# A fourth key tile for VectorE in every second group of attention, and a reordered combining stage

### What is the reference?

```python
def _L0_attn_ref(x, qkv_w, qkv_b, proj_w, proj_b):
    qkv = jnp.einsum('bsd,ed->bse', x, qkv_w) + qkv_b      # 16 heads of 16
    ...
    attn = jax.nn.softmax(jnp.einsum('bhqe,bhke->bhqk', q, k) * scale, axis=-1)
    out = jnp.einsum('bhqk,bhke->bhqe', attn, v)
    ...
    return jnp.einsum('bsd,ed->bse', out, proj_w) + proj_b

def _L0_ffn_ref(x, Wg, W1, W2, W3, Ws1, Ws2, Ws3):
    scores = jax.nn.softmax(xf @ Wg, axis=-1)
    weights, indices = jax.lax.top_k(scores, 4)
    ...                                                    # y: 4 routed experts per token
    z = swiglu(xf, Ws1, Ws2, Ws3)                          # the shared expert
    return (y + z).reshape(B, S, D)

x = x + 0.5 * _L0_ffn_ref(_layernorm(x), ...)
x = x + _L0_attn_ref(_layernorm(x), ...)
x = x + 0.5 * _L0_ffn_ref(_layernorm(x), ...)
```

### Which lines change?

In attention, the odd groups from 3 to 29 (14 groups) take four duets in place of three, with 56 slots in place of 58. They have a slot table and an order of weighings of their own, and so have the group behind each and group 1. In group 0 all diverted scores but the one at slot 12 move to later slots. VectorE fills the second set of values behind group 2, not behind group 0. The copies of the values get one more tile column, so that tile 28 exists plain and scaled by LEAD.

In the combining stage, the transposing of the projection weights moves from ahead of the slots to slot 3, and their scaling on VectorE to behind slot 0. On ScalarE the shared expert's first gates come ahead of the squares of the weights. GpSimd's `pause` memset behind every gather and its wait are gone, and so is the wait for used buffers in the first four tiles.

```diff
@@ combine_project, GpSimd
-                    pool.wait_ge(f_sem("y_used"), (t + 1) * TOPK)
-                    carried(pool, f_sem("seen_pool"))
+                    if t >= AHEAD:
+                        pool.wait_ge(f_sem("y_used"), (t + 1) * TOPK)
                     for k in range(TOPK):
                         ...
-                        if t * TOPK + k >= 1:
-                            pool.wait_ge(f_sem("paused"), t * TOPK + k)
-                        pool.memset(pause[:, 0:P], 0.0).then_inc(f_sem("paused"), 1)
@@ combine_project, TensorE (the loop over ORDER and the product for vb_in become weights())
                 for s in range(SLOTS):
                     ...
                     if s < NT:
                         down(s)
+                    if s == WEIGHTS_AT:      # 3
+                        weights()
@@ combine_project, ScalarE (its copies to wt and pwt move to s == WEIGHTS_AT too)
+                for m in range(HSC):
+                    gated(0, m)
                 act.wait_ge(sem("raw"), 32)
                 for e in range(NE):
                     act.activation(raw_sq, raw[:, e, :], ACT.Square, accum_out=square_sum[:, e:e + 1])
                     ...
-                for m in range(HSC):
-                    gated(0, m)
@@ combine_project, VectorE
+                    if s == 0:
+                        ...
+                        balance_weights(v, own.link, raw, bias, ...)
+                        ...
+                        v.tensor_copy(vwide, ...)
+                    if s == WEIGHTS_AT:
+                        ...
+                        v.tensor_tensor(out_bias[:, :], psV[:, :], out_bias[:, :], ALU.add)
@@ attend
-    KEPT = KT - 3
-    CHUNKS = 2 * KEPT
-    DUETS, DUNITS = 3, 6
-    READS = 2 * DUNITS
+    PLAIN = KT - 3
+    DUETS = [4 if g % 2 == 1 and 1 < g < GROUPS - 1 else 3 for g in range(GROUPS)]
+    KEPT = [KT - n for n in DUETS]
+    CHUNKS = [2 * n for n in KEPT]
+    READS = [4 * n for n in DUETS]
     DIVERTS = (5, 8, 11, 14, 17, 21, 25, 29, 34, 38, 42, 46)
-    LATER_DIVERTS = (12, 14, 16, 18, 20, 23, 26, 30, 34, 38, 42, 46)
+    LATER_DIVERTS = (12, 20, 23, 26, 28, 31, 34, 38, 41, 47, 50, 53)
+    FOUR_DIVERTS = (5, 8, 11, 13, 15, 18, 21, 24, 28, 31, 34, 37, 42, 45, 48, 51)
+    SECOND_DIVERTS = (9, 12, 15, 18, 20, 23, 26, 30, 34, 38, 42, 46)
@@ order
-        at = (14, 22, 30) if g == 0 else (7, 18, 29)
+        at = (14, 22, 30) if g == 0 else (7, 15, 23, 31) if DUETS[g] == 4 else \
+            (9, 19, 29) if g == 1 or DUETS[g - 1] == 4 else (7, 18, 29)
@@ diverts
-        slots = LATER_DIVERTS if g == 0 else DIVERTS
+        slots = LATER_DIVERTS if g == 0 else FOUR_DIVERTS if DUETS[g] == 4 else \
+            SECOND_DIVERTS if g == 1 or DUETS[g - 1] == 4 else DIVERTS
@@ attend, VectorE
-                    if g == 0:
+                    if g == 2:
                         fill(1)
```

More of the change, by code:

```diff
@@ L959, in combine_project @@
     SLOTS = NT + LAG + 1
+    WEIGHTS_AT = 3
     y_in = [env["sem"](f"y_in{s}") for s in range(YS)]
@@ L1117, in turn, with weights @@
                     last.then_inc(sem("turned"), 1)
+                def weights():
+                    pe.wait_ge(sem("raw"), 32)
+                    for n, b in enumerate(ORDER):
+                        if b < NE:
+                            pe.wait_ge(sem("w_scaled"), b + 1)
+                        if n >= 2:
+                            pe.wait_ge(sem("w_out"), n - 1)
+                        for c in range(DC):
+                            last = pe.transpose(psQ[n % 2][:, c * P:(c + 1) * P], raw[:, b, c * P:(c + 1) * P], ident[:, :])
+                        last.then_inc(sem("w_turned"), 1)
+                    pe.wait_ge(sem("w_out"), NW)
+                    pe.wait_ge(sem("vwide"), 1)
+                    for c in range(DC):
+                        last = pe.matmul(psV[:, :], vwide[:, c, :], pwt[:, c, :], start=(c == 0), stop=(c == DC - 1))
+                    last.then_inc(sem("vb_in"), 1)
                 def value(b, u):
                     t = b * TPB + u
+                    if t == 0:
+                        pe.wait_ge(sem("out_bias"), 1)
                     pe.wait_ge(sem("xnt_ready"), 2 * b + u // 2 + 1)
@@ L1154, in _ @@
                     up(0, piece)
[L1155 to L1169, removed]
                 pe.wait_ge(sem("heads"), 3)
@@ L1251, in _ @@
                         gated(s // TPB + 1, s % TPB // 2)
+                    if s == WEIGHTS_AT:
+                        for n, e in enumerate(ORDER):
+                            act.wait_ge(sem("w_turned"), n + 1)
+                            dst = wt[:, :, e * P:(e + 1) * P] if e < NQ else pwt[:, :, (e - NQ) * P:(e - NQ + 1) * P]
+                            act.activation(dst, psQ[n % 2][:, 0:D].rearrange("p (c q) -> p c q", c=DC), ACT.Copy)\
+                               .then_inc(sem("w_out"), 1)
                     if now is not None:
@@ L1354, in _ @@
                         measured(s)
+                    if s == 0:
+                        v.wait_ge(sem("bias"), 16)
+                        v.wait_ge(sem("w_squared"), NE)
+                        balance_weights(v, own.link, raw, bias, square_sum, span, expo_i, expo_f, power, sem("w_scaled"))
+                        v.wait_ge(sem("vbias"), 16)
+                        v.tensor_copy(vwide, vbias[:, :].unsqueeze(2).to_broadcast([P, DC, P])).then_inc(sem("vwide"), 1)
+                    if s == WEIGHTS_AT:
+                        v.wait_ge(sem("pbias"), 16)
+                        v.wait_ge(sem("vb_in"), 1)
+                        v.tensor_tensor(out_bias[:, :], psV[:, :], out_bias[:, :], ALU.add).then_inc(sem("out_bias"), 1)
                     if s < NT and s % TPB == TPB - 1:
@@ L1492, in attend @@
     HALF = 2 * BLK
-    KEPT = KT - 3
-    CHUNKS = 2 * KEPT
-    DUETS, DUNITS = 3, 6
-    READS = 2 * DUNITS
-    UNITS = GROUPS * CHUNKS
+    PLAIN = KT - 3
[3 more added lines that the diff above has]
+    READS = [4 * n for n in DUETS]
+    DUETS_TO = [sum(DUETS[:g]) for g in range(GROUPS + 1)]
+    UNITS_TO = [sum(CHUNKS[:g]) for g in range(GROUPS + 1)]
+    UNITS = UNITS_TO[GROUPS]
+    AT = [(g, i) for g in range(GROUPS) for i in range(CHUNKS[g])]
+    DUET_AT = [(g, x) for g in range(GROUPS) for x in range(DUETS[g])]
     HELD = 3
@@ L1508, in attend @@
     DIVERTS = (5, 8, 11, 14, 17, 21, 25, 29, 34, 38, 42, 46)
-    LATER_DIVERTS = (12, 14, 16, 18, 20, 23, 26, 30, 34, 38, 42, 46)
+    LATER_DIVERTS = (12, 20, 23, 26, 28, 31, 34, 38, 41, 47, 50, 53)
+    FOUR_DIVERTS = (5, 8, 11, 13, 15, 18, 21, 24, 28, 31, 34, 37, 42, 45, 48, 51)
+    SECOND_DIVERTS = (9, 12, 15, 18, 20, 23, 26, 30, 34, 38, 42, 46)
     def order(g):
-        at = (14, 22, 30) if g == 0 else (7, 18, 29)
-        kts = list(range(KEPT))
-        for n, x in zip(at, range(DUETS)):
-            kts.insert(n, KEPT + x)
+        at = (14, 22, 30) if g == 0 else (7, 15, 23, 31) if DUETS[g] == 4 else \
+            (9, 19, 29) if g == 1 or DUETS[g - 1] == 4 else (7, 18, 29)
+        kts = list(range(KEPT[g]))
+        for n, x in zip(at, range(DUETS[g])):
+            kts.insert(n, KEPT[g] + x)
         return kts
@@ L1521, in weigh_slot @@
         kt = order(g)[n]
-        slot = (33 * KT + 10 * n * CHUNKS) // (10 * KT)
-        return max(slot, 2 * kt + LAG) if kt < KEPT else slot
+        slot = (33 * KT + 10 * n * CHUNKS[g]) // (10 * KT)
+        return max(slot, 2 * kt + LAG) if kt < KEPT[g] else slot
     def weighed(g, kt):
@@ L1531, in diverts, with reads_to, steps_to @@
         now = [(slot, g, d) for d, slot in enumerate(FIRST_DIVERTS)] if g == 0 else []
-        slots = LATER_DIVERTS if g == 0 else DIVERTS
+        slots = LATER_DIVERTS if g == 0 else FOUR_DIVERTS if DUETS[g] == 4 else \
+            SECOND_DIVERTS if g == 1 or DUETS[g - 1] == 4 else DIVERTS
         for k, slot in enumerate(slots):
-            if k + 4 < READS:
+            if k + 4 < READS[g]:
                 now.append((slot, g, k + 4))
             elif g + 1 < GROUPS:
-                now.append((slot, g + 1, k + 4 - READS))
+                now.append((slot, g + 1, k + 4 - READS[g]))
         return now
+    def reads_to(g, d):
+        return 4 * DUETS_TO[g] + d
+    def steps_to(g, u):
+        return 5 * sum(1 for n in DUETS[:g] if u < 2 * n)
     with ExitStack() as c:
-        values = sb("values", [P, 2, 2, KT, 2 * HD], F32, c)
+        values = sb("values", [P, 2, 2, KT + 1, 2 * HD], F32, c)
         sums = sb("sums", [P, BLK], F32, c)
@@ L1557, in _ @@
                     for n in range(2):
-                        pool.memset(values[:, r, n, 0:KEPT, 0:HD], 1.0).then_inc(sem("value_ones"), 1)
-                        pool.memset(values[:, r, n, KEPT:, 0:HD], LEAD).then_inc(sem("value_ones"), 1)
+                        pool.memset(values[:, r, n, 0:PLAIN, 0:HD], 1.0).then_inc(sem("value_ones"), 1)
```

(84 more changed lines are left out.)

8 lines of the change are left out of this document (removed).

### What did one profiled run look like?

The page is one execution under the profiler, slowest core; times in us unless marked ns, Lnnn a source line. Parts: engine busy times, 40 slices in busy tenths (PEclk is TensorE's granted clock), DMA queues, the critical chain, the costliest instruction groups (busy, mean ns, idle before and its releaser), DMA issues. The chain is left out here.

```text
span 2903.9 us, 54681 instructions
## 1 busy us (share of the span) xinstructions
PE 2642.2 (91%) x17801; PEld 1086.2 (37%) x17803; DVE 2237.0 (77%) x4357; ACT 2198.8 (76%) x3178; POOL 714.4 (25%) x1002
## 2 busy tenths in 40 slices
PE   5799979969999999999999999999999975999871
PEld 5499845512122212121221221121221262999541
DVE  6777758859888888888888888888888767777454
ACT  4644425569999999999999999999999945444320
POOL 1566668600000000000000000000000014666576
PEclk9999999989999999999999999999999985999986
DMA  6555655520010010010010010010000036555644
GB/s 184 156 171 171 161 121 140 139 58 3 5 25 3 5 25 3 4 25 5 3 25 5 3 25 5 3 27 3 3 18 18 3 101 184 167 171 162 115 126 121
DMA packets 132281, 195.63 MB, mean 67 GB/s; under 512 B 22535, under 2 KB 99527, under 8 KB 130663
## 3 DMA queue, kind: packets, MB, share of 16 engines
q1 hardware_dynamic: 104208, 116.85, 14.3%
q0 software_dynamic: 27648, 75.53, 10.8%
q10 hardware_dynamic: 192, 0.15, 0.0%
HBM read 124.80 MB, written 67.50 MB: 66 GB/s over the span
## 5 line engine op out<-in xcount | busy, mean ns | idle before, releaser
L1693 ACT ACTIVATE RB<-psS 128x1024 f32<-128x1024 f32 x1856 | 1702.1, 1333 | 8.9 <-PE psS L1615 8.8
L1659 PE MATMUL psO<-RB,values 128*32 128x512 f32 x7424 | 991.7, 606 | 0.1
L1615 PE MATMUL psS<-WE 51*128 51x512 f16 x3712 | 664.7, 386 | 37.8 <-SPq L1580 8.1
L1615 PEld LDWEIGHTS psS<-WE 51*128 51x128 f16 x3712 | 164.2, 93 | 1033.8 <-ACT RB L1693 1013.9
L1714 DVE TENSOR_SCALAR scaled<-psO 128x512 int32<-128x512 f32 x384 | 264.7, 689 | 170.0 <-PE psO L1615 164.2
L660 POOL DMA_INDIRECT xg<-xn_d,index x320 | 305.4, 954 | 185.1 <-issue 150.3
L686 PE MATMUL psH<-xgt,chosen 128*128 128x128 f32 x2560 | 341.1, 277 | 0.0
L686 PEld LDWEIGHTS psH<-xgt,chosen 128*128 128x128 f32 x2560 | 314.1, 193 | 0.5 <-issue 0.3
L773 ACT ACTIVATE gate<-psH 128x128 f32<-128x128 f32 x320 | 88.8, 278 | 261.7 <-PE psH L686 253.9
L1659 PEld LDWEIGHTS psO<-RB,values 128*32 128x32 f32 x7424 | 146.3, 108 | 307.1 <-issue 289.4
L695 PE MATMUL psO<-WE,hid 128*128 x640 | 191.0, 381 | 0.6 <-ACT ob L777 0.6
(11 more groups left out here) (245 smaller groups left out, 3248.2 us busy)
## 6 DMA issues: line engine op xcount, KB each, us to landing
pair_d<-ob SPq DMA_DIRECT2D x320, 128.0 KB, 2.1
WE<-part_d SPq DMA_DIRECT2D x84, 128.0 KB
xn_d<-ws SPq DMA_DIRECT2D x64, 128.0 KB, 1.7
WE<-in_W SPq DMA_DIRECT2D x2, 4096.0 KB, 23.9
part_d<-raw SPq DMA_DIRECT2D x32, 256.0 KB, 2.9
xg<-xn_d,index POOLq DMA_INDIRECT x320
RA<-in_x SPq DMA_DIRECT2D x8, 512.0 KB, 7.3
head_d<-sums SPq DMA_DIRECT2D x128, 32.0 KB, 1.9
```

What stands on the lines that cost most here:

```text
L1615: return pe.matmul(ps, K[r][rows, kt * P:(kt + 1) * P], Q[r][rows, first:first + BLK], start=True, stop=True)
L1659: last = pe.matmul(psO[g % 2][32 * j:32 * (j + 1), :], values[:, r, j % 2, kt, :], weights, start=(kt == 0), stop=(kt == order(g)[-1]))
L1693: act.activation(probs[m % RING], psS[m % HELD][:, :], ACT.Exp, scale=SCALE).then_inc(sem("exped"), 1)
```

### How fast was the old version?

| | |
|---|---|
| time, median of 3 (lowest, highest) | 2905.13 us (2904.62, 2906.28) |
| profiled execution: time / span | 2905.61 us / 2903.9 us |
| TensorE matmul busy | 2642.2 us, 91% |
| VectorE busy | 2237.0 us, 77% |
| ScalarE busy | 2198.8 us, 76% |
| GpSimd busy | 714.4 us, 25% |

### What did the forecast say?

The prediction took ScalarE's exponentials to bound attention, with VectorE and TensorE nearly full, and TensorE to be full in the middle of the combining stage. Sum: 2905 - 20 - 5 - 7 = 2873 us, range 2863 to 2894 us.

### What happened to the run time?

Run time stayed within half a per cent, down by 0.22%.

| | before | after |
|---|---|---|
| time, median of 19 | 2906.01 us (2902.76 to 2909.46) | 2899.22 us (2896.52 to 2903.99) |
| ratio, 95% interval | | 0.9978 (0.9970 to 0.9985) |
| span of the profiled execution | 2903.9 us | 2899.0 us |
| first exponential of attention starts | 612.98 us | 606.39 us |
| last exponential ends | 2323.97 us | 2318.15 us |

The forecast was 2873 us. The time after lies outside its range.

What follows compares the result with a forecast made beforehand.

Steps and rivals of the forecast that it cites:

- I expect stalls to eat about 5 us: 20 us gained: Attention: 28 fewer exponentials save ScalarE 25.5 us at most; stalls take about 5 us, leaving 20 us gained.
- 101 to 102 us against 103.6: Attention, two groups: VectorE's 120 instructions, packed closely, estimated at 101 to 102 us, against 103.6 us for ScalarE's 114 exponentials.
- strongest way to the other side: Attention: VectorE late, TensorE stands at its reads, period grows 2 us to 107.5; about 2921 us; chance of slower 0.07.
- The 105.5: Attention: ScalarE's time in us for two groups before the change, at 0.909 us per exponential.
- The first group: Attention's first group: diverts after the first come six slots later or more, against ScalarE's 6.08 us idle; 5 us gained.
- The combining stage: Combining stage: shared expert and first tiles start ahead of weight preparation, gathers lose pacing memsets; 7 us gained.

### Why was the prediction wrong?

**The main cause.** Attention gained nothing from its 28 saved exponentials because TensorE, which works in a fixed order, stood at diverted scores (those that VectorE takes) whose psO bank VectorE had not read yet, and ScalarE ran out of scores behind them. ScalarE lost 1.96 us in each of the 14 pairs of a four-duet and a three-duet group, in four breaks inside the four-duet group, and 1.1 to 1.3 us more behind that group in five of them. By attention's length it is 34 us: the fourth tiles saved 25.7 us of ScalarE's work, and attention was still 8.5 us longer with them (1711.8 us) than in a kernel with three duets everywhere (1703.3). The amount of work was not what stood in the way: with the same instructions and only the slots of the diverted scores moved by one or two places in two tables, the kernel took 2869.9 us against 2903.7 before (ratio 0.9884, 0.9867 to 0.9900), and attention 1683.5 us against 1711.8.

The Trainium skill, page "PSUM — Partial Sum Buffer", section "Engine vs sequencer instructions", says that matmuls start and complete in program order. The trace agrees: behind the diverted score that waited 1.25 us, no plain score overtook it.

**The step that failed** is the term "I expect stalls to eat about 5 us: 20 us gained". The stalls ate about 34 us. The forecast weighed VectorE's work against ScalarE's over a pair of groups, 101 to 102 us against 103.6, found room, and gave the stalls a size without deriving it. The sum was near: VectorE's work in a pair came to about 103 us (a pair of 106.64 us less 3.74 us of its waits), ScalarE's to 104.5. But room over a pair says nothing of where in the pair the engines meet. VectorE took 59.07 us for the four-duet group, ScalarE needs 51.3 us for its 56 exponentials, so VectorE falls up to 8 us behind and catches up in the group that follows. The slots inside the group and the first ones behind it have to follow that lag; they did so by one or two slots too little, and the first slots of the group came up to two too late. The diff had the tables; laying VectorE's order, with its measured 0.60 and 1.135 us steps, beside them would have shown it. Such a replay of the three orders put attention at 1702.5 and 1704 us for the kernels with one table moved, before they ran; they measured 1700.0 and 1705.3. For both tables it gave 20 to 27 us less; 28.3 were measured.

The forecast's strongest way to the other side was the mechanism that came: VectorE late, TensorE standing at its reads in program order, a pair of groups growing by 2 us to 107.5 and the time to 2921 us. It was held unlikely. The pairs did take 106.5 to 107.8 us, but the size was another: a pair had taken 106.3 us before, not 105.5, so it grew by 0.6 us on average (to 106.97), and the fourth tiles cost 8.5 us net, not 28. The 105.5 came from a wrong reading: 200 us divided by the 220 exponentials that the window touched is 0.909 us each, but some of them lie in it only in part; the trace's spacing is 0.917, which makes 106.3 us before and 104.5 for the 114 of a pair after, where the forecast had 103.6.

**With the right order the forecast term holds.** The kernel with three duets everywhere took 2888.7 us and the one with four duets and moved slots 2869.9: the fourth tiles are then worth 18.8 us, of the 20 forecast.

**Where VectorE's load does enter.** With the fourth duet's series steps on half of their columns, which leaves out 4.3 us of VectorE's work a pair, the kernel took 2889.8 us. The breaks inside the group stayed as they were, 1.56 us of idle time, as they had to: the shortened steps come behind those waits in VectorE's order. Those behind the group went. So load moved the second place, and order both.

**The first group: right mechanism, sized too small.** The forecast was 5 us for the later diverted scores of group 0 (those at slots 4 to 12 stayed). ScalarE's stall of 6.08 us is gone, and the first two groups together are 7.7 us shorter (110.73 us from the first exponential to the second normalising step, 118.42 before). The new combining stage alone gives 0.9 us of that (117.57), so about 6.8 us belong to attention's own start. The forecast counted the one stall and took something off. The later slots, the second group's new ones and the moved fill were not tried apart.

**The combining stage: right in size, the way there only in part shown.** Forecast 7 us; attention starts 6.6 us earlier in the trace, and the new combining stage with the old attention took 8.1 us less than the kernel before (ratio 0.9976, 0.9965 to 0.9987). TensorE was busy 10.00 us between 390 and 400 us where it had been 5.13, but 6.70 between 400 and 411 us where it had been 8.23; by 430 us it was 3.5 us ahead (32.92 busy in the 40 us, 29.44 before), so the idle start is about half of the gain, and where the rest came from stays open. What of it the dropped memsets gave, and what the new order, was not tried apart.

**The sum of the measured parts,** in the traces: 6.6 us from the combining stage and 7.7 from the first two groups, less 8.5 lost in the other thirty and 0.9 behind attention: 4.9 us, as between the spans of the two profiled executions (2903.9 and 2899.0 us).

### What carries over to other kernels?

When work is moved from a full engine to one with room, add up the loads first, then lay the orders of both beside each other with measured start-to-start times, for every place at which one in-order engine waits for the other: a wait longer than the queue of finished work ahead of the bottleneck comes straight off the gain. If groups have unequal loads, the places shift from group to group, and the lag of the heavy group sets the first slots of the next. A cheap test of "no room" against "wrong order" is a kernel with the same instructions in other slots beside one with less work in the same slots, if the work left out stands ahead of the waits in question.

### What did the runs show of the hardware?

GpSimd's copy of 464 columns takes 0.57 us where VectorE has no series step at work, and 5.84 us where VectorE works on a series (timelines of GpSimd, first before the change, then after):

```profile
1050.43 0.57 POOL L1572 COPY values<-WE 128x464 f32<-128x464 f32 x1 [50.78 <-PE psO L1659]
```

```profile
1038.19 5.84 POOL L1596 COPY values<-WE 128x464 f32<-128x464 f32 x1 [51.33 <-PE psO L1683]
```

The copy begins when a group's last weighing is done. Before the change VectorE had been waiting for the same event (2.72 us a group) and began its normalising step then, which reads psO; now it is 5 us behind and has the series steps of the next group in work, and the copy ends with them, at 1044.0 us. The Trainium skill, page "SBUF — State Buffer", section "SBUF: two separate sides", says that a VectorE instruction with two SBUF inputs and a GpSimd instruction that reads SBUF exclude each other for the whole instruction. The trace agrees, for a series step has two SBUF inputs; the copy, 0.57 us alone, got no turn between two of them either, and lasted until they were done. It works the other way too: VectorE's 0.42 us tensor_tensor of the normalising step takes 1.56 to 1.66 us where GpSimd adds the output bias at the same time. That was so before the change also, hidden in VectorE's wait of 2.72 us; now it stands in VectorE's full chain in some of the groups.

Durations overstate what back-to-back work costs: a read of VectorE is listed with 0.68 us and the next instruction starts 0.60 us after it, a pair of series steps has 2.35 and 2.27, an exponential alone 1.02 and in a run 0.917. Over the 28 pairs of series steps and 56 short instructions that VectorE has in a pair of groups that is 0.08 us each, 6.7 us, where the whole room was about 1.5 us (104.5 less 103).
